# Routing steps of a graph and feed-forward kernel woven into the light network's first layer, three products to a step

## The edit

All 50 routing steps are woven into the 192 products of the first layer, one after every three products, in four segments of 12, 12, 12 and 14 steps. The first layer now runs for all 32 tiles before the second begins, and the activations of all tiles are kept. The ten rounds of the search, eight products apart, cover the end of the first layer and the start of the second. The light bias b2 enters each second-layer tile as one more product (constants times the bias's high and low halves, made in the first stage), and VectorE adds the result to the residual rows straight away; there are no results between routing steps. Two additions of one column become operations with a scalar operand. GpSimd scatters the shares and positions to `nattab` in the attention stage. The highest share is found by a transpose and a product in place of a reduction by GpSimd. The heavy down weights are split after the search, their low halves by VectorE.

```diff
--- before.py
+++ after.py
@@ -581,9 +587,11 @@
                     w = ps_r[:, :, :].rearrange("p a b -> p (a b)")
                     act.activation(wrow[0:1, :], w[0:1, :], ACT.Copy, scale=YS).then_inc(w_high, 1)
                     act.activation(half_row[32:33, 0, :], w[32:33, :], ACT.Copy, scale=YS).then_inc(w_high, 1)
-                    act.wait_ge(bv_in, 32)
+                    act.wait_ge(bv_in, 64)
                     act.activation(keep["bvw"][0:1, :], bv_sb[0:1, :], ACT.Copy, scale=YS).then_inc(w_high, 1)
                     act.activation(half_row[32:33, 1, :], bv_sb[32:33, :], ACT.Copy, scale=YS).then_inc(w_high, 1)
+                    act.activation(keep["b2w"][0:1, :], b2_sb[0:1, :], ACT.Copy, scale=YS).then_inc(w_high, 1)
...
@@ -864,6 +873,12 @@
                             if t == 0:
                                 pool.wait_ge(ranked, 1)
                             scatter_record(pool, w, ranktab, HALF + t).then_inc(rank_out, 16)
+                for g in range(NG):
+                    pool.wait_ge(share_ready, g + 1)
+                    for u in range(GROUP * g, GROUP * (g + 1)):
+                        pool.indirect_dma_start(out=nattab, out_offset=bass.IndirectOffsetOnAxis(ap=keep["tok"][:, TILES[u]:TILES[u] + 1], axis=0),
+                                                in_=keep["shares"][:, u, :], in_offset=None).then_inc(nat_out, 16)
+                pool.wait_ge(nat_out, 16 * NT)
...
-                    normed.step(dve.scalar_tensor_tensor(keep["s"][:, mine], off[:, mine], 1.0 / YS, rstd2[:, 1], ALU.mult, ALU.mult))
+                    dve.scalar_tensor_tensor(keep["s"][:, mine], off[:, mine], 1.0 / YS, rstd2[:, 1], ALU.mult, ALU.mult).then_inc(share_ready, 1)
+                    dve.wait_ge(share_ready, g + 1)
...
+ROUTE_STEPS = 50
 RECENTRE = 12
-LAST_STEPS = 50 - (NG // 2 - 1) * RECENTRE
+SEGMENTS = [(a, min(a + RECENTRE, ROUTE_STEPS)) for a in range(0, ROUTE_STEPS - 2, RECENTRE)]
+SEGMENTS = SEGMENTS[:3] + [(SEGMENTS[3][0], ROUTE_STEPS)]
 CAP = 87.0
 UNDERFLOW = -87.33654
 LN_SHIFT = 64
 WAYS = 8
 ROUNDS, TOP_BIT = 10, 27
-PER_STEP = 6
-BEFORE_STEPS = 24
-FIRST_BIAS = 3
-FIRST_RESULT = 6
-BEFORE_ROUNDS, PER_ROUND = 12, 8
-PRODUCTS = 3 * (2 * (HL // P) * KC + 2 * GROUP * (HL // P))
+PER_STEP = 3
+PER_ROUND = 8
+HIDDEN = HL // P
+INTO = len(PASSES) * KC
+BACK = 1 + len(PASSES) * HIDDEN
+FIRST_LAYER = NG * HIDDEN * INTO
+FIRST_ROUND = PER_STEP * ROUTE_STEPS + PER_ROUND
 HOT = 8
 FACTS = 6
-SCATTERS = (11, 11, 10)
-def feed_forward(nc, keep, ytab2t, x1tab, nattab, w1h, b2l, w2h, b2h, out, sem):
+SLOTS = 4
...
+def round_at(r):
+    return FIRST_ROUND + PER_ROUND * r
+def tiles_by(products):
+    return max(0, min(NT, (products - FIRST_LAYER) // BACK))
...
+            y_in_t = [res[:, 2 + h].bitcast(F16).rearrange("p s (k e t) -> p s k e t", k=KC, e=2) for h in range(2)]
+            g32 = tmp("light_g32", [P, 2, HIDDEN, GROUP * P], F32)
+            g64 = tmp("light_g64", [P, 2, HIDDEN, GROUP * P], F32)
+            g_hl = tmp("light_g_hl", [P, NG, 2, HIDDEN, GROUP * P], F16)
...
+                    def load_y(g):
+                        wait(sp, h_full, HIDDEN * (g - 1))
+                        sp.dma_start(y_in_t[g % 2].rearrange("p s k e t -> p s (k e t)"), y2t_groups[g]).then_inc(g_in[g % 2], 16)
+                    def load_x1(g):
+                        if 2 <= g < SLOTS:
+                            sp.wait_ge(h_full, HIDDEN * (NG + g - SLOTS + 1))
+                        wait(sp, res_out[g % SLOTS], 16 * GROUP * (g // SLOTS))
+                        sp.dma_start(res[:, g % SLOTS], x1_groups[g]).then_inc(x1_in[g % SLOTS], 16)
+                    def load_up(u):
+                        wait(sp, up_scaled, u - 1)
+                        sp.dma_start(raw[:, u % 2], w1h_quarters[u]).then_inc(raw_in[u % 2], 16)
+                    def load_down(u):
+                        if u < 2:
+                            sp.wait_ge(up_scaled, KC - 1 + u)
+                        wait(sp, down_high, u - 1)
+                        wait(sp, down_low, u - 1)
+                        sp.dma_start(raw[:, u % 2].rearrange("p (c n) -> p c n", c=4), w2h_quarters[u]).then_inc(raw_in[u % 2], 16)
+                    load_y(0)
+                    load_y(1)
+                    sp.dma_start(nat[:, :, :], nattab.rearrange("(p t) n -> p t n", t=NT)).then_inc(nat_in, 16)
                     sp.dma_start(b2h_row[:, :], b2h.partition_broadcast(P)).then_inc(b2_in, 16)
-                    load_heavy(0)
-                    for i in range(TURNS - 1):
-                        for h in range(2):
-                            sp.wait_ge(h_full, i * 4 + 2 * (h + 1))
-                            load_y(i * 2 + (2 + h), h)
-                        sp.wait_ge(heavy_scaled, i * 2 + 2)
-                        load_heavy(i + 1)
-                        for h in range(2):
-                            sp.wait_ge(res_out[h], (i + 1) * (16 * GROUP))
-                            load_x1(i * 2 + (2 + h), h)
-                    sp.wait_ge(nat_out, 16 * NT)
-                    sp.dma_start(nat[:, :, :], nattab.rearrange("(p t) n -> p t n", t=NT)).then_inc(nat_in, 16)
+                    load_up(0)
+                    load_up(1)
+                    load_x1(0)
+                    load_x1(1)
+                    load_y(2)
+                    load_y(3)
+                    load_up(2)
+                    load_y(4)
+                    load_y(5)
+                    load_up(3)
+                    load_y(6)
+                    load_y(7)
+                    load_x1(2)
+                    load_x1(3)
+                    load_down(0)
+                    load_down(1)
+                    load_x1(4)
+                    load_x1(5)
+                    load_down(2)
+                    load_x1(6)
+                    load_down(3)
+                    load_x1(7)
+                    sp.wait_ge(b2_in, 16)
...
-                    def low_half(i, h):
-                        pool.wait_ge(halves_ready, i * 4 + 2 * (h + 1))
-                        pool.tensor_tensor(g_hl[:, h, 1], g64[:, h], g_hl[:, h, 0], ALU.subtract).then_inc(low_ready, 1)
...
-                    for i in range(LAST):
-                        for h in range(2):
-                            low_half(i, h)
-                        heavy_low_halves(i)
-                        scatter_shares(i)
-                        for k in range(2 * GROUP):
-                            pool.wait_ge(res_ready, i * (2 * GROUP) + (k + 1))
-                            store_rows(i, k)
-                    heavy_low_halves(LAST)
-                    pool.wait_ge(b2_in, 32)
-                    for h in range(2):
-                        pool.wait_ge(x1_in[h], LAST * 16 + 16)
-                        pool.tensor_tensor(res[:, h], res[:, h], b2l_row[:, :].unsqueeze(1).broadcast_to([P, GROUP, D]),
-                                           ALU.add).then_inc(late_bias, 1)
-                    for h in range(2):
-                        low_half(LAST, h)
-                    pool.wait_ge(late_bias, 2)
-                    for k in range(LATE_BY_POOL):
-                        pool.wait_ge(late_copied, k + 1)
-                        pool.tensor_tensor(res[:, k // GROUP, k % GROUP], res[:, k // GROUP, k % GROUP], o_tok[:, k % 2],
-                                           ALU.add).then_inc(late_ready, 1)
-                        pool.wait_ge(late_ready, k + 1)
-                        store_rows(LAST, k)
...
+                    for u in range(KC):
+                        low_hidden(2 * u)
+                        low_hidden(2 * u + 1)
+                        low_up(u)
+                    for k in range(NT):
+                        store_rows(k)
...
-                        ch.step(dve.tensor_tensor(centre[:, :], logits[:, NT:NT + 1], s_top[:, :], ALU.min))
+                        ch.step(dve.tensor_scalar(centre[:, :], logits[:, NT:NT + 1], s_top[:, :], None, ALU.min))
...
-                        ch.step(dve.tensor_tensor(logits[:, NT:NT + 1], log_a[:, :], centre[:, :], ALU.add))
-                    def result(i, k):
-                        h, s = k // GROUP, k % GROUP
-                        dve.wait_ge(with_bias, i * (2 * GROUP) + (k + 1))
-                        dve.wait_ge(o_full, i * (2 * GROUP) + (k + 1))
-                        dve.scalar_tensor_tensor(res[:, h, s], ps_o[k % 2][:, :], 1.0 / ZS, res[:, h, s], ALU.mult, ALU.add
+                        ch.step(dve.tensor_scalar(logits[:, NT:NT + 1], log_a[:, :], centre[:, :], None, ALU.add))
...
+                    def result(k):
+                        g, s = k // GROUP, k % GROUP
+                        dve.wait_ge(o_full, k + 1)
+                        dve.wait_ge(x1_in[g % SLOTS], 16 * (g // SLOTS + 1))
+                        dve.scalar_tensor_tensor(res[:, g % SLOTS, s], ps_o[k % 2][:, :], 1.0 / ZS, res[:, g % SLOTS, s], ALU.mult, ALU.add
```

(141 more changed lines are left out.)

285 lines of the change are left out of this document (98 added, 187 removed).

## The computation

```python
def ffn(x, gamma, w1, b1, w2, b2):
    h = rms_norm(x, gamma)
    h = jax.nn.gelu(h @ w1 + b1, approximate=False)
    return h @ w2 + b2

def coor_descent_route(x, routing_token, num_tokens):
    s = jnp.einsum('bnd,d->bn', x, routing_token)
    constant = EPS * jnp.log(K_ROUTE)                  # EPS = 0.1, K_ROUTE = 8
    b, a = -jax.nn.relu(s), 0
    for _ in range(50):
        a = constant - EPS * jax.nn.logsumexp((s + b) / EPS, axis=-1, keepdims=True)
        b = -jax.nn.relu(s + a)
    scores = jnp.exp((s + a + b) / EPS)
    sel_scores, sel_idx = jax.lax.top_k(scores, num_tokens)
    return sel_scores + (1.0 - sel_scores), sel_idx

x = x + gnn(layernorm(x), adj, ...)
y = layernorm(x)
light_out = ffn(y, gamma_light, w1_light, b1_light, w2_light, b2_light)      # hidden 256
sel_scores, sel_idx = coor_descent_route(y, routing_token, 512)
routed_out = ffn(y[sel_idx], gamma_heavy, w1_heavy, b1_heavy, w2_heavy, b2_heavy)  # hidden 2048
x = x + light_out + zeros.at[sel_idx].set(routed_out * sel_scores)
```

## Where the time went without the edit

| | before |
|---|---|
| median of 3 runs | 978.56 us (976.71 to 978.82) |
| the profiled execution | 976.61 us |
| its span | 974.9 us |
| mean granted TensorE clock | 0.845 |
| PE busy | 691.8 us (71%) |
| DVE busy | 608.1 us (62%) |
| POOL busy | 500.7 us (51%) |
| ACT busy | 478.3 us (49%) |
| first-layer products, L1793 | x192, 50.0 us |
| second-layer products, L1808 | x192, 56.9 us |
| bias additions by DVE, L1664 | x24, 37.1 us, mean 1546 ns |

### One profiled run, no edit

How to read it: one execution, slowest core, us unless ns; L and a number is a source line. 1 busy time by engine, 2 the same in 40 slices (tenths; PEclk the granted TensorE clock), 3 DMA queues, 4 the chain that set the end, 5 groups by cost and what they waited for, 6 DMA issues and landing times. The chain is left out here.

```text
span 974.9 us, 10443 instructions
## 1 busy us (share of the span) xinstructions
PE 691.8 (71%) x3174; PEld 334.2 (34%) x3174; DVE 608.1 (62%) x1668; ACT 478.3 (49%) x710; POOL 500.7 (51%) x453
## 2 busy tenths in 40 slices
PE   6666669577704687899889999716846646359997
PEld 2423234233301233444334444313423323134443
DVE  4797847988854465886858865413563677473411
ACT  3766879687802244674647767516246324002200
POOL 2254395686267777776747510004897892530000
PEclk9667789799956789999999999958879858758999
DMA  9999999999576566998858831239184640211000
GB/s 344 399 382 373 365 338 396 390 396 387 221 213 200 167 184 203 291 299 259 283 169 284 264 122 66 92 120 372 45 307 139 223 163 0 87 56 31 1 11 33
DMA packets 81425, 211.48 MB, mean 217 GB/s; under 512 B 13138, under 2 KB 14162, under 8 KB 80852
## 3 DMA queue, kind: packets, MB, share of 16 engines
q1 hardware_dynamic: 58388, 139.86, 38.5%
q0 software_dynamic: 22976, 70.90, 23.9%
HBM read 167.11 MB, written 43.61 MB: 216 GB/s over the span
## 5 line engine op out<-in xcount | busy, mean ns | idle before, releaser
L856 POOL DMA_INDIRECT y_src<-qytab,idx x160 | 162.1, 1013 | 58.1 <-issue 46.6
L450 DVE FIND_INDEX8 raw<-ones,adj_sb 128x8 uint32<-128x1032 f32 x128 | 154.5, 1225 | 0.0
L889 PE MATMUL u_bank<-y_src,diag 128*128 128x512 f32 x320 | 146.9, 607 | 3.9 <-ACT diag L951 3.9
L1044 DVE CUSTOM_DVE_ANT_0 dot_junk<-own_src,y_src,rk 128x512 f32<-128x512 f32 x160 | 110.3, 748 | 53.1 <-DMA y_src<-qytab,idx 51.0
L559 ACT ACTIVATE counted_junk<-adj_sb 128x4096 f16<-128x4096 uint32 x32 | 115.9, 3621 | 14.5 <-DMA adj_sb<-in_adj 14.5
L907 PE MATMUL o_bank<-wv,mix_t 128*128 128x512 f16 x384 | 97.6, 408 | 29.5 <-DVE mix_t L1076 29.5
L680 PE MATMUL ps_q<-m_hl,y_t 128*128 128x512 f16 x384 | 105.8, 416 | 12.5 <-ACT q L576 6.6
L889 PEld LDWEIGHTS u_bank<-y_src,diag 128*128 128x128 f32 x320 | 59.5, 194 | 68.6 <-issue 68.1
L384 POOL TENSOR_SCALAR y<-xg,mv,rstd 128x512 f32<-128x512 f32 x32 | 67.1, 2096 | 29.9 <-DMA qytab<-y 29.2
L1808 PE MATMUL ps_o<-w2l_hl,light_g_hl 128*128 128x512 f16 x192 | 56.9, 444 | 15.9 <-DVE res L1654 9.6
L660 PE MATMUL ps_t<-ident,y_rows 128*128 128x128 f16 x256 | 23.5, 245 | 61.1 <-POOL y_rows L389 61.1
(11 more groups left out here) (336 smaller groups left out, 1344.5 us busy)
## 6 DMA issues: line engine op xcount, KB each, us to landing
adj_sb<-in_adj SPq DMA_DIRECT2D x32, 2048.0 KB, 11.5
xg<-in_x SPq DMA_DIRECT2D x8, 1024.0 KB, 12.8
qytab<-y SPq DMA_DIRECT2D x32, 256.0 KB, 11.2
qytab<-q SPq DMA_DIRECT2D x32, 256.0 KB, 10.8
x1tab<-x SPq DMA_DIRECT2D x32, 256.0 KB, 4.4
y2ttab<-y_t SPq DMA_DIRECT2D x32, 256.0 KB, 3.4
y_in_t<-y2ttab SPq DMA_DIRECT2D x8, 1024.0 KB, 8.2
res<-x1tab SPq DMA_DIRECT2D x8, 1024.0 KB, 6.3
```

Of the source, the lines that this page charges most:

```text
L450: last = dve.max_index(raw[:, t // GROUP % 2, t % GROUP, r * FIRST:(r + 1) * FIRST], ones8[:, :], adj_sb[:, t % ADJ, r, :])
L856: pool.indirect_dma_start(out=y_src[:, c % RING, :], out_offset=None, in_=qy_rows, in_offset=bass.IndirectOffsetOnAxis(ap=idx[:, u, n:n + ...
L889: pe.matmul(u_bank[b][:, :], diag[:, (CHUNK0[u] + n) % DIAGS, :], y_src[:, (CHUNK0[u] + n) % RING, :], start=(n == 0), stop=False, skip_gr ...
L1044: dve.tensor_tensor_reduce(out=dot_junk[:, c % JUNK], in0=own_src[:, u % QR, 0], in1=y_src[:, c % RING], scale=1.0, scalar=rk[:, TILES[u], ...
```

## On the chip

The edit saved 3.3% of the run time.

| | before | after |
|---|---|---|
| median | 978.56 us | 946.71 us (945.01 to 947.43) |
| ratio to before, run beside it | 1 | 0.967, 95% interval 0.964 to 0.970 |
| the profiled execution, its span | 976.61, 974.9 us | 946.12, 944.3 us |
| mean granted TensorE clock | 0.845 | 0.856 |
| first light product to first selection | 192.4 us | 161.1 us |

The kernel is faster by 32 us. The stretch in which the change acts gives 31.3 us of that.

A forecast was written before the change was run, and what follows sets the result against it. No engine bounds the 192.4 us stretch by volume; it is a chain of routing steps, then the search. Steps 50, turns 14, scores 6, search 28, products 43, stalls 2, end 8: 151 us, a gain of 41, so 938 us, range 920 to 958.

The forecast's parts named there:

- the weaving of three products to a step: Routing steps: six products took 1.47 us, three products 0.8 us, taken as 1.0 us each, 50 us in all.
- a chain of routing steps, with bias additions and results between them: First light product to first selection, 192.4 us: no engine bounds it by volume; 384 products are 89 us.
- 50 steps and three turns: First light layer, 60.5 us: steps at 1.0 us each, 50 us, and three of four turns at 3 to 4 us.
- fourth turn, final scores, positions: Ahead of the search, 9.5 us: the last of four turns at 3 to 4 us, plus 6 us for scores and positions.
- search: Search rounds at 2.8 us each, with a result and some waiting for GpSimd in each: 28 us.
- remaining products with stalls: After the search: 186 of 416 products left, 43 us, plus 2 us for stalls: 45 us.
- last store and barrier: End of the stretch, ahead of the first selection: 8 us.
- The turns: Between step segments: four turns of logarithm and exponential, 3 to 4 us each, 14 us together.
- The stalls at the end: In the remaining products: 2 us of stalls behind the low halves of the heavy weights.
- The scalar form of an addition: The addition of a single column, 14.99 us before, is turned into a scalar form.
- operands shared with GpSimd: The single-column addition lasted 14.99 us because GpSimd was at work on shared operands meanwhile.
- The strongest way to the other side: Short waits of every step hold TensorE's clock low throughout; some 225 us for steps, rounds, products; kernel about 1011 us; slower 0.04.

## Review

### Why the prediction was partly right

**The outcome.** It forecast 938 us with a range of 920 to 958; the kernel took 946.7 us, 32 us less than before instead of 41. The main cause of the gain is that GpSimd's scatters and the bias additions no longer stand ahead of the routing steps and of what these wait for. It is not the weaving of three products to a step, with which the prediction's sum begins. The kernel before with the bias by a product, the scatters moved and the columns' operations in scalar form, but with its old order, took 927.6 us: 50 us less than before, and 19 us less than the changed kernel. The new order, with what comes with it (the highest share by a product, the heavy down weights split late), thus costs 19 us beside these parts. In the profiled executions the two are 17.0 us apart, 14.3 us of it in the stretch from the first light product to the first selection. Taken alone, the bias product gave 14 us (963.2) and the moved scatters 22 us (955.2). The other 14 us appear only when they stand together with the scalar form. No run separates the pairing from the form, but the traces point to the pairing: with either part alone the last addition of a column, 14.99 us before, took 0.16 and 0.91 us, so that the form had little left to save. What the new order alone would make of the kernel before was not tried: it too takes the additions from between the steps, and with the bias added by VectorE again the changed kernel lost nothing. Nor were the scatters put back into it. So the runs show that these parts gain without the order, and not that the order would have gained nothing without them.

That the forecast came near is no luck: it is a sum over the new stretch, and each term came within 5.3 us. But such a sum does not say what made the old stretch long.

**The step that failed: what set the length of the stretch before.** The prediction read the stretch as a chain of routing steps, with bias additions and results between them. It named the additions and the scatters as taken out of the way, but gave neither a price, and shortened the steps from six products to three. But products are needed wherever they stand, and TensorE was busy for nearly all of an undisturbed six-product step. What cost time was TensorE's idle time. The table gives it for the stretch from the first light product to the first selection, by the windows view of each kernel; its last column is the time from the total of the last routing step to that of the first search round:

| kernel | stretch, us | TensorE busy | idle | last step to search |
|---|---|---|---|---|
| before | 192.4 | 118.7 | 73.7 | 20.2 |
| before, bias by a product | 182.1 | 119.2 | 62.9 | 17.0 |
| before, scatters moved | 172.6 | 115.6 | 57.0 | 14.6 |
| before, all parts but the order | 146.8 | 114.7 | 32.1 | 6.7 |
| changed | 161.1 | 118.2 | 42.9 | 11.2 |
| changed, bias added by VectorE | 160.1 | 113.2 | 46.9 | 11.2 |
| changed, without the halves of the heavy up weights | 151.5 | 116.7 | 34.8 | 7.4 |
| changed, 14 products more ahead of each turn | 134.8 | 111.0 | 23.8 | 9.0 |

Busy time moves by 8 us over all eight, idle time by 50.

**Where the idle time of before came from.** Behind the work on the first eight tiles GpSimd's queue held 11 scatters, and eight stores behind them. Most came 1.27 us apart; the scatters began at 686.57 us, and the first store only at 701.64 us. With the stores late, the rows of the residual for the second eight tiles came late, and VectorE's bias addition, waiting for them, held up the next routing step. The timeline of the kernel before:

```profile
705.79 0.28 PE L1783 MATMUL ps_a<-part_sum,eighths 128*128 128x1 f32 x2
...
710.50 0.96 POOL L1576 DMA_INDIRECT out<-res,tok  x1 [0.30 <-issue]
711.49 4.21 POOL L1566 TENSOR_TENSOR light_g_hl<-light_g,light_g_hl 128x1024 f16<-128x1024 f32 x2
714.38 1.88 DVE L1664 TENSOR_TENSOR res<-res,b2l_row 128x512 f32<-128x512 f32 x1 [9.45 <-DMA res<-x1tab]
716.48 0.58 PE L1783 MATMUL ps_a<-part_sum,eighths 128*128 128x1 f32 x2 [9.09 <-DVE junk L1640]
```

From total to total, 10.69 us passed. With the bias by a product alone this gap was 12.83 us, since the second layer then waited for GpSimd's low halves behind the same queue. With both parts, and the old order, a step there took 1.65 us. Two waits stood behind one another here, and the removal of one only shows the other. The start of the search is such a place too. With the bias by a product alone VectorE waited 11.69 us there for the DMA that loads the scattered shares; with the scatters moved alone two of its operations waited 4.4 us each for GpSimd's addition of the bias; with both parts and the scalar form one wait of 1.57 us for GpSimd was left. Not all idle time went with them: in that kernel TensorE still stood idle for 5.61 and 4.45 us ahead of the second layer of the first and third eight tiles, for GpSimd's low halves.

**Why the order costs.** At a turn, which here is the place between two segments of steps, the chain needs a logarithm, an exponential and VectorE's operations between them before the next step. In the old order TensorE had 24 products to do there, and in the kernel that took 927.6 us it worked through all of the first such turn, 6.83 us. The changed kernel has three, so that TensorE stands idle at the three turns for 3.31, 5.34 and 5.91 us and for 9.20 us ahead of the search. At the first turn 2.6 us of this are two loads of ScalarE's tables of 1.28 us each, one ahead of the logarithm and one ahead of the exponential; at the second ScalarE still halves activations until 688.46 us, and at the third VectorE waits 2.95 us for GpSimd. The second turn, with the two loads, and the start of the search:

```profile
685.54 0.28 PE L1776 MATMUL ps_a<-part_sum,eighths 128*128 128x1 f32 x2
685.68 0.81 PE L1795 MATMUL ps_h<-res,w1l_hl 128*128 128x512 f16 x3
688.48 1.28 ACT L1733 ACT_TABLE_LOAD   x1
689.96 1.28 ACT L1729 ACT_TABLE_LOAD   x1
691.83 0.58 PE L1776 MATMUL ps_a<-part_sum,eighths 128*128 128x1 f32 x2 [5.34 <-DVE junk L1643]
692.27 1.44 PE L1795 MATMUL ps_h<-res,w1l_hl 128*128 128x512 f16 x3
...
733.34 0.60 PE L1780 MATMUL ps_n<-count,ones_f 128*128 128x8 f32 x2 [9.20 <-DVE count L1699]
```

The turns alone do not make the 14.3 us by which the stretch is longer than in the kernel of 927.6 us, though. Over the steps TensorE was idle for 14.6 us here and 17.2 us there, where it waited for the low halves and had no products beside the last 14 steps. The difference comes behind the steps: 8.0 against 0.2 us idle in the final scores, where the old order has 12 products, 7.2 against 4.8 us in the search, 13.0 against 9.9 us behind it, and 3.5 us more of busy time.

With 14 products put ahead of each of the three turns the kernel took 916.6 us, 30 us less. That confirms by removal that missing cover costs time, but only part of the size is accounted for. The three turns still hold 7.2 us of idle time in place of 14.6 us: none at the second, 3.78 us at the third, and 3.44 us at the first, where TensorE now waits for the DMA of the next tiles' rows. The 42 products, at 3.83 / 17 = 0.225 us each, are 9.5 us that the steps' stretch now holds at no cost, and that are gone from behind the search. The search itself is 7.0 us shorter, its start 2.2 us, and the granted clock of the whole stretch is 0.92 in place of 0.83. Of the 30.6 us between the two profiled executions 26.3 us lie in the stretch, the rest ahead of it and behind it, where the kernels are the same. A stall of 5.91 us near the end is gone too: there TensorE waited for a result that stood in VectorE's queue behind the low half of a heavy down weight, which ScalarE had got late:

```profile
786.22 1.91 ACT L1744 ACTIVATE w2h_sb<-heavy_raw 128x2048 f16<-128x2048 f32 x1 [26.79 <-DMA heavy_raw<-in_L_ffn_w_heavy]
788.16 2.29 DVE L1672 SCALAR_TENSOR_TENSOR w2h_sb<-heavy_raw,w2h_sb 128x2048 f16<-128x2048 f32 x1 [5.25 <-ACT w2h_sb L1744]
790.37 1.28 DVE L1667 SCALAR_TENSOR_TENSOR res<-ps_o,res 128x512 f32<-128x512 f32 x2
791.11 0.61 PE L1807 MATMUL ps_o<-b2w,c 128*128 128x512 f16 x1 [5.91 <-DVE res L1667]
```

The search, ScalarE's activations and this stall shifted with the products' positions; no run alters them alone. Ahead of the search TensorE still waits 6.97 us.

**The terms of the sum.** The prediction had 151 us for the stretch, and it took 161.1 us.

| term | predicted, us | measured, us |
|---|---|---|
| 50 steps and three turns | 60.5 | 64.1 |
| fourth turn, final scores, positions | 9.5 | 9.8 |
| search | 28 | 31.4 |
| remaining products with stalls | 45 | 50.3 |
| last store and barrier | 8 | 5.5 |

The steps were right in kind: 0.79 us each at the full clock, slower at its lower level. The turns were too small: 3 to 4 us were taken, and the second took 691.83 - 685.54 = 6.29 us from total to total, with one step of 0.79 us in it. The stalls at the end were taken as 2 us, and the one shown above is 5.91 us. The count of the remaining products was right, 43 us predicted and 42.8 us busy from the search's end on.

**The scalar form of an addition.** The prediction listed the addition of one column, 14.99 us before, as turned into a scalar form, and thereby out of the way. By the trace of the changed kernel the addition passes in 0.21 us, but the wide operations after it wait for GpSimd in its place: 2.95 us at one turn, and 3.98 us ahead of the final scores. Timeline of the changed kernel, GpSimd's and VectorE's rows at that turn and in the search:

```profile
704.93 4.06 POOL L1607 TENSOR_TENSOR w1h_sb<-heavy_scaled,w1h_sb 128x2048 f16<-128x2048 f32 x1
706.07 2.95 DVE L1635 TENSOR_SCALAR args<-logits,centre 128x33 f32<-128x33 f32 x1
...
751.72 4.06 POOL L1607 TENSOR_TENSOR w1h_sb<-heavy_scaled,w1h_sb 128x2048 f16<-128x2048 f32 x1 [1.71 <-ACT w1h_sb L1740]
751.74 4.33 DVE L1697 TENSOR_TENSOR reached<-score,cand 128x256 f32<-128x256 f32 x1
```

Each ends with the GpSimd operation that began before it. With these halves of the heavy up weights left out, the operation of 3.98 us took 0.18 us, and the kernel 935.8 us: 11 us of the change's possible gain are lost in such waits. The Trainium skill, page "SBUF — State Buffer", section "Who interferes with whom", says that VectorE shares one pair of SBUF ports with GpSimd, which one holds for a whole instruction, and that an instruction of VectorE with two SBUF inputs, or in a two-port mode, contends for it. The trace agrees: the comparison of scores with candidates, two inputs, took 4.33 us here against 0.42 us undisturbed. The prediction gave operands shared with GpSimd as the reason of the 14.99 us; the two have none in common here, the addition reads log_a and centre, and GpSimd the heavy weights, the residual and b2. What became of the 14.99 us has a second reason: most of it, 8.93 us, was GpSimd's addition of the bias to the last rows, which the bias product removes.

**The strongest way to the other side.** The lower TensorE clock throughout, for about 1011 us, did not come: the granted clock was 0.81 over the steps, and 0.856 over the span against 0.845 before. It was right in small. Behind the idle 5.34 us of the second turn the clock fell, and came back after three steps; windows of the changed kernel:

```profile
691.80:697.00 5.20, 5.17 (x18) 3.19 (x19) 0.78 (x6) 4.98 (x4) 0.00 (x0) 0.51 0.01 3
697.00:704.00 7.00, 6.93 (x43) 4.03 (x41) 2.07 (x16) 3.96 (x6) 1.15 (x1) 1.00 0.37 120
```

At 0.51, the lower of the two levels, three products took 1.44 us; at the full one 0.81 us. So the uncovered second turn costs its idle time and, in the three steps behind it, by estimate 3 x 0.73 = 2.2 us more (the first step lasted 693.79 - 692.27 = 1.52 us instead of 0.79 us).

**The bias product in the new order.** With the bias added by VectorE again, in the changed kernel, it took 942.9 us, and the intervals overlap. What gave 14 us in the old order is worth nothing measurable in the new one, where no routing step stands behind an addition.

### What to carry to other kernels

Where a serial chain is woven into bulk work, keep the bulk work for the places where the chain takes longest, such as a logarithm, an exponential or the start of a search, instead of an even share per step: 42 products moved to three turns, with the search shifted behind them, brought 30 us here. Judge a change of many parts by the kernel with all of them but the one that gives it its name; here that one cost 19 us while the others brought 50. Before an arithmetic operation is blamed for its wait, look at what stands ahead of it in the queue of the engine that it waits for, above all at rows of DMA issues.

### What the runs showed of the hardware

- One VectorE addition of a single column waited through four GpSimd operations that ran one after another, 787.20 to 804.16 us, and not through one: 14.99 us for 0.2 us of work. VectorE's turn did not come in between. It did in the kernel before with the scatters moved: there the same addition ended with the first GpSimd operation that it met (0.91 us), and the two operations of 128x32 behind it with one GpSimd operation each (4.44 and 4.42 us).
- An operation with a scalar operand waits or passes by its width here: one column took 0.21 us beside a GpSimd operation of 4.06 us, and 33 columns took 2.95 us beside the same one. The clipped sums of 128x32, which have a scalar operand and write out an accumulator, kept their 0.25 us beside such an operation (684.28 and 685.07 us in the changed kernel).
- GpSimd's indirect DMA issues took 0.96 us in the median, up to 1.46 us, with 0.30 us between them, so most stood 1.27 us apart: 32 of them are some 40 us of a queue that also does arithmetic. Moved to the attention stage they took 0.97 us in the median.
- At every turn between two segments of steps ScalarE loads a table of 1.28 us ahead of the logarithm and another ahead of the exponential: 2.6 us in which the chain stands.
